# Second cross-attention: six score banks in chunks of three steps, one query projection per pair, sums folded on GpSimd

## What was changed

The two projection banks join the four score banks, so that three score steps, of two banks each, go before three steps of weighing. The queries of a pair are projected with one 128-wide matmul per half of the contraction; ScalarE copies the result once as it is (QD) and once with the two halves of the partitions exchanged (QX). GpSimd adds the two halves of its tile of sums, and TensorE sums 256 columns instead of 512.

```diff
+NACC = NSB
+CHUNK = 3
+STEP_BANKS = ((0, 1), (2, 3), (4, 5), (0, 1), (2, 3), (4, 5), (4, 5), (0, 1), (2, 3))
+LEFT_BY_SCORES = 2 * 6 + 2
...
-        QP = QR[:, 0:2 * S].rearrange("p (u k) -> p u k", u=2)
+        QD, QX = QR[:, 0:S], QR[:, S:2 * S]
...
-        SC = [SP_[0], SP_[1], SP_[2], TP[1]]
+        SC = [SP_[0], SP_[1], SP_[2], TP[1], PJ[0], PJ[1]]
+
+        def score_bank(n):
+            return SC[STEP_BANKS[n // 2][n % 2]]
+
+        def left_by_step(s_):
+            before = [m for m in range(s_ - NSG, s_) if STEP_BANKS[m % NSG] == STEP_BANKS[s_]]
+            return 2 * max(before) + 2
...
+                pool.wait_ge(c_acc, g * NACC + NSB - 1)
+                pool.tensor_tensor(acc[:, u, 0:S], acc[:, u, 0:S], acc[:, u, S:2 * S], ALU.add).then_inc(c_acc, 1)
...
-                    projected(p, n, 0, QP[:, :, :].rearrange("p u q -> p (u q)"), 2 * S, scale=SCL)
+                    act.wait_ge(pjc_mm, p * NPC + n + 1)
+                    act.activation(QD, PJ[n % 2][:, 0:S], ACT.Copy, scale=SCL)
+                    for j in range(2):
+                        ins = act.activation(QX[64 * j:64 * j + 64, :], PJ[n % 2][64 - 64 * j:128 - 64 * j, 0:S], ACT.Copy,
+                                             scale=SCL)
+                    ins.then_inc(pjc_out, 1)
...
-                    project(p, n, [((64 * j, 64 * j + 64), (u * S, u * S + S), wq[:, c, 64 * u:64 * u + 64],
-                                    latT[:, c, :], c == 0, c == DC - 1)
-                                   for u in range(2) for c in range(DC) for j in range(2)])
+                    project(p, n, [((0, P), (0, S), wq[:, c, :], latT[:, c, :], c == 0, c == DC - 1) for c in range(DC)])
...
             def keys_c(p, g):
+                pe.wait_ge(c_kept, g * NSC + LEFT_BY_SCORES + ONE)
...
             def values_p(p, g, first=False):
+                pe.wait_ge(c_kept, g * NSC + LEFT_BY_SCORES + ONE)
...
-            def score_steps(p, u, steps):
+            def score_steps(p, u, steps, first=False):
                 g = 2 * p + u
                 for s_ in steps:
                     if s_ == 0:
                         pe.wait_ge(pjc_out, p * NPC + (NKU if u else NKU - 2) + ONE)
-                    if s_ == NSG - 1:
-                        pe.wait_ge(pjc_out, p * NPC + (NKU if u else NKU - 1) + ONE)
-                    pe.wait_ge(c_kept, g * NSC + max(0, 2 * s_ - 2) + ONE)
-                    if s_ < 2:
-                        pe.wait_ge(c_kept, g * NSC + ONE)
+                    if s_ == 2:
+                        pe.wait_ge(pjc_out, p * NPC + (NPC if u else NKU) + ONE)
+                    elif first is False or s_ > 2:
+                        pe.wait_ge(c_kept, g * NSC + left_by_step(s_) + ONE)
                     for i in range(2 if s_ < NSG - 1 else 1):
                         n = 2 * s_ + i
                         for j in range(2):
-                            mm = pe.matmul(SC[(NSC * u + 2 * s_ + j) % 4][:, i * S:(i + 1) * S],
+                            mm = pe.matmul(score_bank(2 * s_ + j)[:, i * S:(i + 1) * S],
                                            keyC[64 * j:64 * j + 64, u, n * P:(n + 1) * P],
-                                           QP[64 * j:64 * j + 64, u, :], start=True, stop=True)
+                                           (QD if u == j else QX)[64 * j:64 * j + 64, :], start=True, stop=True)
...
-                for s_ in range(0, NSG, 2):
-                    steps = range(s_, min(s_ + 2, NSG))
+                for s_ in range(0, NSG, CHUNK):
+                    steps = range(s_, min(s_ + CHUNK, NSG))
...
-                pe.wait_ge(c_acc, (g + 1) * (NSB - 1))
-                for k in range(2):
-                    mm = pe.matmul(OP[:, S:2 * S], ones[:, :], acc[:, u, k * S:(k + 1) * S],
-                                   start=(k == 0), stop=(k == 1))
-                mm.then_inc(c_sum, 1)
+                pe.wait_ge(c_acc, (g + 1) * NACC)
+                pe.matmul(OP[:, S:2 * S], ones[:, :], acc[:, u, 0:S], start=True, stop=True).then_inc(c_sum, 1)
```

More of the change, by code:

```diff
@@ L707, in sums_c @@
                     if n > 1:
-                        pool.wait_ge(c_acc, g * (NSB - 1) + n - 1)
+                        pool.wait_ge(c_acc, g * NACC + n - 1)
                     pool.tensor_tensor(acc[:, u, :], bank_c(u, 0) if n == 1 else acc[:, u, :], bank_c(u, n), ALU.add)\
                         .then_inc(c_acc, 1)
+                pool.wait_ge(c_acc, g * NACC + NSB - 1)
+                pool.tensor_tensor(acc[:, u, 0:S], acc[:, u, 0:S], acc[:, u, S:2 * S], ALU.add).then_inc(c_acc, 1)
             sums_c(0, 0)
@@ L923, in kept @@
                     w = 2 * S if n < NSC - 2 else S
-                    act.activation(x, SC[(NSC * u + n) % 4][:, 0:w].rearrange("p (k q) -> p k q", q=S),
+                    act.activation(x, score_bank(n)[:, 0:w].rearrange("p (k q) -> p k q", q=S),
                                    ACT.Copy).then_inc(c_kept, 1)
@@ L1358, in _ @@
                 key_unit(0, n)
-            score_steps(0, 0, range(NSG))
+            score_steps(0, 0, range(NSG), first=True)
             values_p(0, 0, first=True)
@@ L1776, in maxima @@
                     w = 2 * S if n < NSC - 2 else S
-                    bank = SC[(NSC * u + n) % 4][:, 0:w]
+                    bank = score_bank(n)[:, 0:w]
                     dve.wait_ge(c_scored, g * NSC + n + 1)
```

## The program it belongs to

```python
x = layer_norm(image_embeds, ln1_g, ln1_b)          # (2, 4096, 256)
l = layer_norm(latents, ln2_g, ln2_b)               # (2, 256, 256)
q = l @ Wq
k, v = jnp.split(jnp.concatenate([x, l], axis=1) @ Wkv, 2, axis=-1)
q, k, v = (to_heads(q), to_heads(k), to_heads(v))   # 16 heads of 64
w = jnp.einsum('bhqd,bhkd->bhqk', q * scale, k * scale)
w = softmax(w, axis=-1)
out = jnp.einsum('bhqk,bhkd->bhqd', w, v)
return out.transpose(0, 2, 1, 3).reshape(B, S_lat, INNER) @ Wo
```

## Where the time went without the edit

| what | before |
|---|---|
| time, median of 3 (us) | 2279.76 (2279.4 to 2281.76) |
| profiled execution: time / span (us) | 2280.23 / 2278.4 |
| mean granted TensorE clock | 0.936 |
| PE busy (us, share of the span) | 2040.1 (90%) |
| VectorE busy | 1494.4 (66%) |
| ScalarE busy | 1323.1 (58%) |
| GpSimd busy | 1007.0 (44%) |
| share of PE in the chain that ended last | 72% |

### One profiled run, no edit

The page is one execution under the profiler, slowest core; times in us unless marked ns, Lnnn a source line. Parts: engine busy times, 40 slices in busy tenths (PEclk is TensorE's granted clock), DMA queues, the critical chain, the costliest instruction groups (busy, mean ns, idle before and its releaser), DMA issues.

```text
span 2278.4 us, 42258 instructions
## 1 busy us (share of the span) xinstructions
PE 2040.1 (90%) x14132; PEld 1275.0 (56%) x14132; DVE 1494.4 (66%) x2277; ACT 1323.1 (58%) x2355; POOL 1007.0 (44%) x934
## 2 busy tenths in 40 slices
PE   6899998999976168999999999999999999988889
PEld 2645445544535034566655666476556665566766
DVE  4577754788849965666666676656666666673522
ACT  3477764577749114766667676647676666763311
POOL 4266553465630000646555474636464655654000
PEclk9999999999986569999999999999999999998759
DMA  8623318544226301000000000200000000002000
GB/s 299 151 55 60 84 69 268 121 97 88 58 84 213 126 1 38 8 8 7 7 0 7 7 7 0 81 8 8 0 7 7 7 7 0 7 0 92 1 0 10
DMA packets 63569, 119.42 MB, mean 52 GB/s; under 512 B 7900, under 2 KB 48111, under 8 KB 57711
## 3 DMA queue, kind: packets, MB, share of 16 engines
q1 hardware_dynamic: 63474, 118.19, 18.3%
HBM read 95.89 MB, written 22.28 MB: 52 GB/s over the span
## 4 chain that ended last, share of the span: by engine, by line
PE 72%; DVE 9%; ACT 8%; issue 6%; DMA 3%; POOL 1%; SPq 0%; ACTq 0%; DVEq 0%; POOLq 0%
PE proj_bank L1223 22%; PE score_bank L1305 9%; PE score_bank L1291 8%; PE proj_bank L1112 5%; PE score_bank L1072 4%; ACT RS L887 3%; PE turn_bank L1097 3%; ACT RS L924 3%; PE turn_bank L1094 3%; DMA key_parts<-RK 2%; PE score_bank L1321 1%; PE proj_bank L1097 1%; PE score_bank L1333 1%; DVE RS L328 1%; DVE RS L1642 1%
## 5 line engine op out<-in xcount | busy, mean ns | idle before, releaser
L709 POOL TENSOR_TENSOR RV<-RV,RS 128x512 f32<-128x512 f32 x480 | 612.3, 1276 | 60.3 <-ACT RS L887 23.2
L1781 DVE TENSOR_TENSOR RK<-score_bank,RK 128x512 f32<-128x512 f32 (+1 forms) x400 | 263.8, 659 | 166.3 <-PE turn_bank L1291 81.0
L1804 DVE TENSOR_TENSOR RS<-RS,turn_bank 128x1024 f32<-128x1024 f32 (+1 forms) x288 | 311.6, 1156 | 85.1 <-PE turn_bank L1237 85.1
L1556 DVE CUSTOM_DVE_ANT_0 RS<-score_bank,RS 128x1024 bf16<-128x1024 f32 x256 | 306.8, 1216 | 79.1 <-PE score_bank L1072 75.9
L709 POOL TENSOR_TENSOR RV<-RS 128x512 f32<-128x512 f32 x32 | 41.0, 1282 | 685.6 <-ACT RS L887 685.6
L924 ACT ACTIVATE RS<-score_bank 128x512 f32<-128x512 f32 (+1 forms) x432 | 247.4, 577 | 156.8 <-DVE RK L1781 122.6
L1291 PE MATMUL score_bank<-QR,RK 64*128 64x256 f32 x1632 | 291.4, 397 | 41.2 <-ACT RS L924 40.7
L887 ACT ACTIVATE RS<-RS 128x1024 f32<-128x1024 f32 (+1 forms) x288 | 288.9, 1010 | 2.6 <-DVE RS L1804 2.0
L1305 PE MATMUL score_bank<-RS,RV 128*64 128x256 f32 x2176 | 271.8, 389 | 2.5 <-ACT RS L887 2.5
L1291 PEld LDWEIGHTS score_bank<-QR,RK 64*128 64x128 f32 x1632 | 188.4, 186 | 134.1 <-ACT RS L924 89.9
L1223 PE MATMUL proj_bank<-RK,RX 128*128 128x128 f32 x2048 | 238.4, 276 | 0.0
(11 more groups left out here) (267 smaller groups left out, 3224.9 us busy)
## 6 DMA issues: line engine op xcount, KB each, us to landing
RX<-ctx_dram SPq DMA_DIRECT2D x32, 512.0 KB, 4.8
key_parts<-RK SPq DMA_DIRECT2D x32, 384.0 KB, 4.2
RS<-key_parts SPq DMA_DIRECT2D x32, 384.0 KB, 4.8
RX<-ctxT_dram SPq DMA_DIRECT2D x8, 1024.0 KB, 10.7
RS<-mask_dram SPq DMA_DIRECT2D x8, 1024.0 KB, 7.6
RS<-maskT_dram SPq DMA_DIRECT2D x8, 1024.0 KB, 6.7
RS<-key_parts SPq DMA_DIRECT2D x32, 256.0 KB, 4.8
context_normed<-RX SPq DMA_DIRECT2D x16, 512.0 KB, 3.8
```

The costliest lines, as they stand in the source:

```text
L709: pool.tensor_tensor(acc[:, u, :], bank_c(u, 0) if n == 1 else acc[:, u, :], bank_c(u, n), ALU.add)\
L1556: dve.tensor_tensor_reduce(unread[:, i % 2, :], [WIDE0, WIDE1][i % 2][:, :], maskb[:, t, c * 1024:(c + 1) * 1024], 1.0, NEG, ALU.add, ALU. ...
L1781: ins = dve.tensor_tensor(run_max[:, 0:w], bank, run_max[:, 0:w], ALU.max)
L1804: dve.tensor_tensor(x, x, TP[0][:, S:2 * S].unsqueeze(1).broadcast_to(list(x.shape)), ALU.add)\
```

## On the chip

Run time went down by 2.4%.

The changed kernel takes 2225.15 us (median, 2222.43 to 2227.26), beside 2280.09 us for the kernel before on the same chip: a ratio of 0.9757, 95% interval 0.974 to 0.9774, or 55 us less. In its profiled execution (2222.43 us) PE is busy 1974.1 us where it was 2040.1, GpSimd 1030.7 where it was 1007.0, and VectorE and ScalarE stay within 3 us of what they were. The mean granted clock is 0.935 as against 0.936, so it explains nothing here.

The account below looks back on a forecast made before the run. The prediction took TensorE to bound the kernel in the loop over sixteen head pairs. Its terms, 30 + 22 + 14 = 66 us off 2280 us, gave near 2214 us; it predicted 2215 us, between 2193 and 2248.

Parts of the forecast that it names:

- Bank waits: Score stage: six banks let ScalarE catch up while TensorE weighs three steps; some 30 of 40.7 us of waits go.
- Switches: Score stage: three chunks instead of five, each with 0.35 us fixed cost, save 0.7 us a head, about 22 us.
- Sum over the keys: Half of TensorE's four summing passes go, 0.45 us a head, 14 us; GpSimd's extra add stays hidden.
- Query projection: Query unit: TensorE saves about 0.9 us a pair, but ScalarE ends the wait, with three evacuations for one; nothing counted.
- The other side: Score stage: VectorE and ScalarE set its pace, only 14 us return, fold and query evacuations show; 2296 us; slower: 0.06.

## Looking back

### Why the prediction came near, and where it missed

The main cause of the 55 us: with the two projection banks as score banks, three score steps can go ahead, so TensorE waits less for banks and goes three rounds of scoring and weighing in each head instead of five. With four banks and chunks of two put back, and the rest of the change kept, the kernel took 2273.19 us instead of 2225.15: 48 of the 55 us are theirs. The long chunk needs the banks. Six banks with chunks of two took 2254.95 us, 19 us less than four banks with chunks of two; chunks of three then brought 28 us more. Chunks of three on four banks took 2418.27 us.

- **Bank waits, forecast 30 us.** This was that six banks let ScalarE catch up, so that some 30 of the 40.7 us of waiting in the rows of TensorE's matmuls (PE) would go. In time it came out about right: 19 us from the banks, and 10 to 13 us of what the longer chunk brought were shorter waits, some 30 us together. Yet the step as it was argued missed: 24.7 us are left in PE's rows, so 16 went. Two things lie behind that. A wait stands in the rows of the weight loads too, where it fell from 89.9 to 50.0 us, and PE's rows show only a part of it: one chunk of the kernel before took 0.27 us longer than the one ahead of it with no wait in PE's rows and 0.39 us in the weight loads'. And the forecast overlooked that the seventh step writes the banks of the sixth: it waits 0.66 or 0.56 us in nearly every head, and with another order of banks the kernel took 2211.14 us, 14 us less.
- **Switches, forecast 22 us.** A switch here is the change from scoring to weighing and back, priced at a fixed 0.35 us a chunk. By that price a chunk of three takes 5.51 us, and 5.58 us were measured. What the chunks of three bring beyond shorter waits is 15 to 18 us, somewhat less than forecast; that is a remainder, as no run changed the number of switches without the waits. The Trainium skill, "TensorEngine Tiling (Array Packing)", section "Tiling Modes", says that a change of tiling mode, and not of tile, drains the engine. The rows agree as far as they go: scores run on 64 rows by 128 columns (64*128 in the row), weighing on 128 by 64, and by the estimate above a change costs 0.17 us, half of the 0.35. That the fixed cost is such a drain, and nothing else at the ends of a chunk, no run here shows.
- **Sum over the keys, forecast 14 us.** The step, that half of TensorE's passes go while GpSimd's extra add (the fold) stays hidden, holds: with the fold alone taken out the kernel took 2235.72 us, 10 us more, and 0.43 us more in each of the two projection stages, or 13 us in fifteen pairs. The fold takes 0.74 us and ends 2.3 us before TensorE needs it. The shorter score stage took 1.3 of the 4.4 us that lay between GpSimd's last add and the sum, where 2.2 us were forecast.
- **Query projection, counted as nothing.** This missed. With the old projection put back alone the kernel took 2218.16 us, 7 us less, and a pair of heads 0.32 us less, which makes 5 us in fifteen pairs. The forecast knew that ScalarE ends the wait behind the query unit and that it gets three copies for one, but set the 0.9 us that TensorE was to save against them. TensorE's matmuls there did get 0.5 to 0.6 us shorter, but that only brings it sooner to the wait. ScalarE comes out of an exponential, and its three copies end 1.06 us after it, where the one copy ended 0.78 us after it. So TensorE's wait grew from 0.26 to 1.05 us and took back more than the shorter matmuls saved.
- **The other side, 2296 us, if VectorE and ScalarE set the pace of the score stage.** They do not: its full chunks ran at 5.5 to 5.6 us, which is TensorE's own pace by the price above, save for the step whose banks are used twice running.

The terms of the forecast made 66 us and 55 came. By the stages of the steady loop, fifteen pairs gave 48.6 us in the scores (52 forecast) and 13 us in the sum (14 forecast), and lost 4 us in the key stage at the query unit (nothing forecast): that loss and a few us in the scores are the difference. The single runs make 48 + 10 - 7 = 51 us, and each of these differences of two times is uncertain by about 5 us, so the last few us can't be shared out.

### What to carry to other kernels

Before lengthening a run of matmuls to save switches, count the buffers that it fills: the longer chunk was worth 28 us with a bank pair for each step and cost some 143 us without, an estimated 35 of them at the lower clock that TensorE was granted after standing still. When buffers are given out in a repeating order, look at the seam where the order is broken; a buffer used twice running is a wait in every round. And where another engine ends the wait behind a unit of work, shortening that unit gains nothing, and instructions added to the other engine there show: three copies for one cost TensorE 0.28 us a pair.

### What the runs showed of the hardware

A change between two shapes of tile on TensorE costs an estimated 0.17 us in this kernel, half of the fixed 0.35 us in chunks of one, four and six parts of the same work (1.21, 3.80 and 5.58 us). In the run with chunks of three on four banks, TensorE stood still for 2.64 or 2.90 us in each head; in some twenty of the heads, not in all, its granted clock then fell to 0.50, the lower level of 1.2 GHz, and work that takes 2.81 us took 4.50 us. ScalarE's copy of 64x256 takes as long as that of 128x256, 0.38 us: half the partitions save nothing here, and so exchanging two halves took two copies at full price. The Trainium skill, "ScalarE: Activation LUTs", section "Rules for kernel authors", gives some 0.3 us for an instruction whose bias is a pointer operand, and 0.83 ns per element, by which 256 elements are an estimated 0.51 us. These copies are given no bias, and their row shows 0.38 us.
